# ScalarE instead of GpSimd multiplies the dense chain's x3 rows by 1 + eps

## The chip, the cores and the metric

One core of a Trainium2 chip. The metric is the time of one execution on the device, in microseconds; the kernel before was timed in three runs. The engines are TensorE (PE in the profile), VectorE (DVE), ScalarE (ACT), GpSimd (POOL) and SyncE (SP, which issues most DMAs).

## The reference

Four graph layers follow each other, each with a residual and a layer norm, on 50,000 nodes of 128 features and 12,500 edges:

```python
edge_index = jnp.stack([src, dst])
x = _layernorm(x + gcn(x, edge_index, ...))       # 3 layers of (h @ W)[src] * norm, summed by dst
x = _layernorm(x + gat(x, edge_index, ...))       # attention, 4 heads
x = _layernorm(x + mpn(x, edge_index, ...))       # 4 rounds of messages
x = _layernorm(x + gine(x, edge_index, edge_attr_128, ...))
# in the last one:
    msg = jax.nn.relu(h[src] + edge_attr)
    aggr = jax.ops.segment_sum(msg, dst, num_segments=n)
    z = (1.0 + eps) * h + aggr
    z = jax.nn.relu(_batchnorm(z @ W1, g1, b1))
    z = jax.nn.relu(_batchnorm(z @ W2, g2, b2))
    return z + h
```

`h` in the last layer is x3, the rows after the third layer norm. The change is about the product `(1.0 + eps) * h`.

## The kernel before

Most nodes receive no edge. For them the three first layers reduce to a chain of dense steps: the **dense chain**, which goes over all 50,000 nodes in 98 chunks of 512 rows (the last has 336). The nodes that edges reach are worked on by edge, in 25 groups of 512 edges, in **edge layers**: graph layers 0 to 2 (phase `gcn`), the attention layer (`gat`), message rounds 0 to 3 (`mpn`, 100 groups counted through) and the last layer (`gine`). From graph layer 1 on, a group fetches its source rows with four indirect DMAs on GpSimd, and no group of a layer can gather before the whole layer ahead of it is stored. A phase `src` does the dense chain for the edges' source rows at the start. All of this is in one block.

A dense chunk `k` passes these steps: `load` (SP), transposition `xT`, three products with ReLU (`h1` to `h3`), residual and statistics `res1` (VectorE), `norm1` (ScalarE), transposition, two products with ReLU and a projection (`g0`, `g1`, `gp`), `res2`, from chunk 24 on squares on GpSimd (`sq2`, L1009), `norm2` (ScalarE), `gain` (GpSimd, adds a constant row, L1294), a product `sp`, `res3`, `norm3` (ScalarE, L1042; its result is x3 in `dense_x`), and then `gram` (TensorE, L1423, a 129-column product per 128 rows), `store` (x3 to DRAM) and **`zeta`**: (1 + eps) times x3 into `dense_hidden`, which `zst` stores as `z_nodes`. Chunks use seven buffer slots, chunk k the slot k mod 7. Chunk k + 7 is loaded after `norm3` of chunk k and begins its first ReLU after both stores of chunk k.

The order of each engine's queue is made ahead by a planner, `timetable`: a list of steps, each with its engine, a cost in microseconds, a rank (lower goes first) and what it needs. It steps through time, gives each free engine the ready step of lowest rank and hands out PSUM banks. The orders are then fixed, and semaphores carry the dependencies. Edge steps have ranks from their layer and group; dense chunks from 39 on have ranks spread over attention, rounds and last layer; chunks 0 to 38 have rank 2000 + k, behind all others. Gathers on GpSimd have the rank of their group; `zeta`, `gain` and `sq2` have ranks of -5 and -6, ahead of every gather.

After the block come the batch-norm statistics, two scatters of the edge nodes' rows, the last layer's two products over all nodes, and the final normalisation.

## Time and profile before

| | |
|---|---|
| median of 3 runs | 3557.48 us (3545.75 to 3561.04) |
| the profiled execution, its own time | 3551.47 us |
| its span, first to last instruction | 3549.8 us |
| mean granted TensorE clock | 0.927 |
| busy: PE / DVE / ACT / POOL | 2851.2 / 2295.6 / 2177.6 / 2050.9 us |
| 98 multiplies by 1 + eps on GpSimd | 167.35 us |

The profile gives each engine's busy time and, for an idle stretch, what released it. The granted clock is the share of TensorE's full speed that it was allowed. The profile leaves buffer numbers out of the names, and calls `x3_table` x_table. As the order of every queue is fixed, the n-th instruction of a kind in the trace is the n-th in the order, and so a row can be given its chunk.

### The profile page before, as it was taken

How to read it: one execution, taken by the hardware profiler on the slowest of the kernel's cores; microseconds unless marked ns; L12 is line 12 of the kernel's file. 1: busy time of each engine (PE TensorE's matmuls, PEld its weight loads, DVE VectorE, ACT ScalarE, POOL GpSimd, SP SyncE). 2: the span in 40 equal slices, each digit the busy share in tenths (PEclk: the TensorE clock that was granted, in tenths of full speed). 3: DMA queues.
4: the chain of work that ended last, by engine and by line, in shares of the span. 5: the costliest groups of instructions: out<-in, count | busy, mean ns of one | idle time of the engine just before them, and what ended most of it. 6: DMA issues, size and time to landing. Idle time of an engine off the chain costs nothing. (4 is left out here: it accounts for less than half of the span.)

```text
span 3549.8 us, 51087 instructions
## 1 busy us (share of the span) xinstructions
PE 2851.2 (80%) x15142; PEld 2011.8 (57%) x15142; DVE 2295.6 (65%) x6279; ACT 2177.6 (61%) x4818; POOL 2050.9 (58%) x1911
## 2 busy tenths in 40 slices
PE   0298868899976867878788999999767649999897
PEld 0176645778855555555566766666545524444465
DVE  2767746556678687776886767767786522333488
ACT  0177658767644656656577777767766414444596
POOL 0178867758664665655647868787855747270000
PEclk9999989999988888988899999999988769999999
DMA  3175487667665212212126646566656754462398
GB/s 106 54 212 161 126 251 226 178 182 220 190 191 163 83 58 77 71 51 75 50 73 186 205 146 193 164 185 190 176 168 185 214 147 152 132 198 83 123 330 279
DMA packets 674259, 555.10 MB, mean 156 GB/s; under 512 B 60591, under 2 KB 550534, under 8 KB 673841
## 3 DMA queue, kind: packets, MB, share of 16 engines
q1 hardware_dynamic: 625988, 469.12, 43.5%
q0 software_dynamic: 48000, 82.71, 8.9%
q8 instruction: 128, 2.10, 0.2%
q14 instruction: 143, 1.17, 0.1%
HBM read 327.63 MB, written 233.32 MB: 158 GB/s over the span
## 5 line engine op out<-in xcount | busy, mean ns | idle before, releaser
L1055 POOL DMA_INDIRECT arena<-mpn_table,idx x400 | 431.2, 1078 | 116.4 <-issue 110.6
L1042 ACT ACTIVATE dense_x<-dense_rows,dense_shift,dense_rstd 128x128 f32<-128x128 f32 x880 | 360.1, 484 | 41.2 <-DVE dense_shift L1035 40.7
L650 PE MATMUL bank<-ident,arena 128*128 128x128 f32 x1700 | 266.4, 295 | 129.5 <-DMA arena<-mpn_table,idx 43.1
L1763 DVE TENSOR_TENSOR arena<-arena 128x512 f32<-128x512 f32 x350 | 285.6, 823 | 104.5 <-ACT arena L1578 66.9
L650 PEld LDWEIGHTS bank<-ident,arena 128*128 128x128 f32 x1700 | 211.2, 152 | 201.6 <-issue 128.0
L1572 ACT COPY arena<-bank 128x512 f32<-128x512 f32 x375 | 211.8, 582 | 151.8 <-PE bank L650 83.0
L1768 DVE TENSOR_TENSOR_SCAN arena<-arena 128x512 f32<-128x512 f32 x192 | 272.2, 1418 | 37.9 <-ACT arena L1578 19.9
L2265 ACT ACTIVATE hidden<-bank,bn 128x512 f32<-128x512 f32 x196 | 152.1, 776 | 210.5 <-PE bank L675 202.8
L662 PE MATMUL bank<-bias,ones_bf 128*128 128x512 bf16 (+1 forms) x519 | 205.6, 396 | 93.1 <-ACT dense_cols L1578 23.2
L2282 DVE BATCH_NORM_STATS2 ystat<-bank 128x6 f32<-128x512 f32 x98 | 68.3, 697 | 324.3 <-PE bank L675 324.3
L1055 POOL DMA_INDIRECT arena<-gcn_table,idx x200 | 191.9, 959 | 98.4 <-issue 65.7
L1290 POOL TENSOR_SCALAR dense_hidden<-dense_x,eps 128x512 f32<-128x512 f32 x98 | 167.3, 1709 | 104.3 <-ACT dense_x L1042 102.3
L675 PE MATMUL bank<-dense_cols,Wg 128*128 128x512 f32 x392 | 205.7, 633 | 18.8 <-ACT dense_cols L1572 13.0
L1572 ACT COPY dense_cols<-bank 128x512 f32<-128x512 f32 x294 | 167.4, 581 | 69.3 <-PE bank L650 67.5
L675 PE MATMUL bank<-hidden,V 128*128 128x512 f32 x392 | 192.8, 614 | 13.2 <-ACT hidden L2265 4.4
L999 DVE BATCH_NORM_STATS2 dense_st<-dense_rows 128x6 f32<-128x128 f32 x880 | 191.9, 281 | 7.6
L675 PE MATMUL bank<-z_cols,V 128*128 128x512 f32 x392 | 185.8, 596 | 2.4 <-ACT z_cols L2259 2.4
L1768 DVE TENSOR_TENSOR_SCAN arena<-arena,bank 128x512 f32<-128x512 f32 x96 | 122.0, 1270 | 98.1 <-PE bank L650 97.9
L1578 ACT ACTIVATE dense_hidden<-bank,cb 128x512 f32<-128x512 f32 x196 | 133.1, 683 | 77.0 <-PE bank L675 73.5
L1578 ACT ACTIVATE arena<-bank,cb 128x512 f32<-128x512 f32 x200 | 136.0, 684 | 59.0 <-PE bank L675 54.6
L1055 POOL DMA_INDIRECT arena<-in_x,src_i x100 | 96.5, 965 | 125.9 <-POOLq L532 97.0
L1763 DVE TENSOR_TENSOR arena<-arena,bank 128x512 f32<-128x512 f32 x225 | 147.9, 676 | 31.1 <-PE bank L667 28.3
(299 smaller groups left out, 7925.9 us busy)
## 6 DMA issues: line engine op xcount, KB each, us to landing
arena<-keep_row SPq DMA_DIRECT2D x225, 256.0 KB, 4.5
gcn_table<-arena SPq DMA_DIRECT2D x150, 256.0 KB, 3.5
mpn_table<-arena SPq DMA_DIRECT2D x150, 256.0 KB, 3.1
arena<-gcn_table SPq DMA_DIRECT2D x125, 256.0 KB, 4.0
arena<-mpn_table SPq DMA_DIRECT2D x100, 256.0 KB, 3.7
dense_rows<-in_x SPq DMA_DIRECT2D x97, 256.0 KB, 3.6
x_nodes<-dense_x SPq DMA_DIRECT2D x97, 256.0 KB, 3.9
z_nodes<-dense_hidden SPq DMA_DIRECT2D x97, 256.0 KB, 3.5
```

The lines of the kernel that those rows point to most:

```text
L650: ins = nc.tensor.transpose(bank[:, j * P:(j + 1) * P], src[0:P, j, :], ident[0:P, 0:P])
L662: nc.tensor.matmul(bank[0:P, 0:J * D].rearrange("p (j d) -> p j d", j=J), ones_bf[:, 0:P], bias3[:, row, :].unsqueeze(1).to_broadcast([128 ...
L675: ins = nc.tensor.matmul(bank[:, 0:C], w, cols[:, 0:C], start=(i == 0), stop=(i == len(parts) - 1))
L999: ins = nc.vector.bn_stats(st[:, j, :], rows_[0:P, j, :])
L1042: ins = nc.scalar.activation(to[0:P, j, :], rows_[0:P, j, :], ACTF.Identity, bias=shift[:, j:j + 1], scale=rstd[:, j:j + 1])
L1055: return nc.gpsimd.indirect_dma_start(out=to, out_offset=None, in_=frm, in_offset=bass.IndirectOffsetOnAxis(ap=index, axis=0))
L1290: nc.gpsimd.tensor_scalar(nm(dT1[u])[0:P, 0:J, :], dX[u][0:P, 0:J, 0:D], eps1[0:P, 0:1], None, ALU.mult).then_inc(S("zetas"), 1)
L1572: nc.scalar.copy(to, psum[b][:, 0:to.shape[1]]).then_inc(S(f"drained{b}"), 1)
L1578: nc.scalar.activation(to, psum[b][:, 0:to.shape[1]], ACTF.Relu, bias=bias).then_inc(S(f"drained{b}"), 1)
L1763: return nc.vector.tensor_tensor(out_, in0, in1, op)
L1768: return nc.vector.tensor_tensor_scan(summed(to), d0, d1, start, op0, op1)
L2265: ins = nc.scalar.activation((h0, h1)[c][u][:, 0:C], psum[b][:, 0:C], ACTF.Relu, bias=bn[:, b_t1 + c:b_t1 + c + 1], scale=bn[:, b_s1 + c:b ...
```

## The change

`zeta` goes from GpSimd's `tensor_scalar` to a Copy activation with a per-row scale on ScalarE. In the planner's list its cost becomes 0.6 instead of 1.3 and its rank that of its chunk instead of -5. The semaphores, the waits and the stores are the same.

```diff
@@ -740,7 +740,7 @@
             add((d, "norm3", k), "ACT", 1.7, rank, (d, "inv3", k))
             add((d, "gram", k), "PE", 0.95, rank, (d, "norm3", k))
             add((d, "store", k), "SP", 0.4, rank, (d, "norm3", k), lag=3.6)
-            add((d, "zeta", k), "POOL", 1.3, -5, (d, "norm3", k))
+            add((d, "zeta", k), "ACT", 0.6, rank, (d, "norm3", k))
             add((d, "zst", k), "SP", 0.4, rank, (d, "zeta", k), lag=3.6)
 
         for k in range(EG):
@@ -1074,7 +1074,7 @@
             for phase in ("dense", "src"):
                 for n, key in enumerate([key for key in order["POOL"] if key[0] == phase and key[1] == "gain"]):
                     gain_turn[phase, key[2]] = n + 1
-            zeta_turn = {key[2]: n + 1 for n, key in enumerate([key for key in order["POOL"] if key[1] == "zeta"])}
+            zeta_turn = {key[2]: n + 1 for n, key in enumerate([key for key in order["ACT"] if key[1] == "zeta"])}
             res3_turn = {key[2]: n + 1 for n, key in enumerate([key for key in order["DVE"] if key[0] == "src" and key[1] == "res3"])}
 
             with nc.Block() as block:
@@ -1284,11 +1284,6 @@
                             b, n = bank["dense", "gp", k][0]
                             pool.wait_ge(S(f"drained{b}"), n)
                             squares(pool, dG[u][0:P, 0:J * D], dT1[u][0:P, 0:J * D])
-                            return
-                        if step == "zeta":
-                            pool.wait_ge(S("normed"), turn["dense", "norm3", k])
-                            nc.gpsimd.tensor_scalar(nm(dT1[u])[0:P, 0:J, :], dX[u][0:P, 0:J, 0:D], eps1[0:P, 0:1], None,
-                                                    ALU.mult).then_inc(S("zetas"), 1)
                             return
                         pool.wait_ge(S("normed"), turn["dense", "norm2", k])
                         nc.gpsimd.tensor_tensor(nm(dT1[u])[0:P, 0:J, :], dX[u][0:P, 0:J, 0:D],
@@ -1606,6 +1601,11 @@
                     def dense(step, k):
                         u = k % UD
                         P, J = shape(k)
+                        if step == "zeta":
+                            act.wait_ge(S("normed"), turn["dense", "norm3", k])
+                            nc.scalar.activation(nm(dT1[u])[0:P, 0:J, :], dX[u][0:P, 0:J, 0:D], ACTF.Copy,
+                                                 scale=eps1[0:P, 0:1]).then_inc(S("zetas"), 1)
+                            return
                         if step == "h1r" and k >= UD:
                             act.wait_ge(S(f"dense_out{u}"), 32 * (k // UD))
                         if step == "norm1" and k >= UD:
```

The planner orders all engines anew. Three places follow.

GpSimd late in graph layer 0, before. `in_x,dst_g` are gathers of the groups' own rows, `node_slot,src_i` look-ups; L1290 is the multiply.

```order
L1055 DMA arena<-in_x,dst_g 128x128 x8
L1290 TENSOR_SCALAR dense_hidden0<-dense_x0,eps1 128x512
L1294 TENSOR_TENSOR dense_hidden1<-dense_x1,c_all 128x512
L1055 DMA arena<-in_x,dst_g 128x128 x4
L1294 TENSOR_TENSOR dense_hidden2<-dense_x2,c_all 128x512
L1055 DMA found<-node_slot,src_i 128x2 x4
L1290 TENSOR_SCALAR dense_hidden1<-dense_x1,eps1 128x512
L1055 DMA found<-node_slot,src_i 128x2 x4
L1290 TENSOR_SCALAR dense_hidden2<-dense_x2,eps1 128x512
L1055 DMA found<-node_slot,src_i 128x2 x12
```

And GpSimd there now.

```order
L1055 DMA found<-node_slot,src_i 128x2 x4
L1289 TENSOR_TENSOR dense_hidden0<-dense_x0,c_all 128x512
L1055 DMA arena<-in_x,dst_g 128x128 x4
L1055 DMA found<-node_slot,src_i 128x2 x8
L1289 TENSOR_TENSOR dense_hidden1<-dense_x1,c_all 128x512
L1055 DMA found<-node_slot,src_i 128x2 x4
L1289 TENSOR_TENSOR dense_hidden2<-dense_x2,c_all 128x512
L1055 DMA found<-node_slot,src_i 128x2 x28
```

The multiplies are gone between the gathers, and look-ups come sooner.

GpSimd at the end of the block, before; `x3_table` are the gathers of the last edge layer, four to a group.

```order
L1290 TENSOR_SCALAR dense_hidden4<-dense_x4,eps1 128x512
L1294 TENSOR_TENSOR dense_hidden5<-dense_x5,c_all 128x512
L1055 DMA arena<-x3_table,idx 128x128 x4
L1294 TENSOR_TENSOR dense_hidden6<-dense_x6,c_all 84x512
L1055 DMA arena<-x3_table,idx 128x128 x4
L1290 TENSOR_SCALAR dense_hidden5<-dense_x5,eps1 128x512
L1290 TENSOR_SCALAR dense_hidden6<-dense_x6,eps1 84x512
L1055 DMA arena<-x3_table,idx 128x128 x44
```

And now.

```order
L1055 DMA arena<-x3_table,idx 128x128 x4
L1289 TENSOR_TENSOR dense_hidden4<-dense_x4,c_all 128x512
L1289 TENSOR_TENSOR dense_hidden3<-dense_x3,c_all 128x512
L1055 DMA arena<-x3_table,idx 128x128 x24
L1009 TENSOR_TENSOR dense_hidden5<-dense_rows5 128x512
L1009 TENSOR_TENSOR dense_hidden6<-dense_rows6 84x512
L1289 TENSOR_TENSOR dense_hidden5<-dense_x5,c_all 128x512
L1009 TENSOR_TENSOR dense_hidden3<-dense_rows3 128x512
L1289 TENSOR_TENSOR dense_hidden6<-dense_x6,c_all 84x512
L1289 TENSOR_TENSOR dense_hidden3<-dense_x3,c_all 128x512
L1009 TENSOR_TENSOR dense_hidden3<-dense_rows3 128x512
L1289 TENSOR_TENSOR dense_hidden3<-dense_x3,c_all 128x512
```

Before, the last eleven groups were gathered with no dense chunk left. Now six are, and behind them come chunks of slots 5, 6 and 3, slot 3 twice.

ScalarE in the last edge layer, before, at two third normalisations (L1042, slots 2 and 3); L1021 is a standard deviation, L1739 and L1747 are steps of an edge group, L1051 is a second normalisation.

```order
L1042 ACTIVATE dense_x2<-dense_rows2,dense_shift2,dense_rstd2 128x128 x4
L1739 ACTIVATE arena<-arena 128x512
L1021 ACTIVATE dense_std0<-dense_mv0,std_eps 128x4
L1572 COPY dense_cols2<-bank6 128x512
L1042 ACTIVATE dense_x3<-dense_rows3,dense_shift3,dense_rstd3 128x128 x4
L1578 ACTIVATE dense_hidden2<-bank0,cb 128x512
L1051 ACTIVATE dense_x0<-dense_rows0,dense_rstd0 128x128 x4
```

And now, at slots 0 and 3.

```order
L1042 ACTIVATE dense_x0<-dense_rows0,dense_shift0,dense_rstd0 128x128 x4
L1021 ACTIVATE dense_std3<-dense_mv3,std_eps 128x4
L1606 ACTIVATE dense_hidden0<-dense_x0,eps1 128x512
L1567 COPY dense_cols1<-bank5 128x512
L1042 ACTIVATE dense_x3<-dense_rows3,dense_shift3,dense_rstd3 128x128 x4
L1606 ACTIVATE dense_hidden3<-dense_x3,eps1 128x512
L1747 ACTIVATE arena<-arena,last 128x128 x8
L1021 ACTIVATE dense_std1<-dense_mv1,std_eps 128x4
L1739 ACTIVATE arena<-arena 128x512
```

The multiply (L1606) stands right behind its normalisation or one row later. It does so for 65 of 98 chunks.

## Rows read from the trace of the kernel before

**Rows 1.** Busy time by stretch: PE, PEld, DVE, ACT, POOL, then clock, DMA share, GB/s.
```profile
157.70:783.90 626.20, 530.82 (x3245) 400.52 (x3245) 387.01 (x1599) 444.04 (x1096) 462.14 (x455) 0.96 0.68 195
783.90:954.50 170.60, 170.02 (x1190) 141.69 (x1189) 109.48 (x346) 115.91 (x306) 124.91 (x123) 0.99 0.69 201
954.50:1177.10 222.60, 160.95 (x905) 128.61 (x904) 178.61 (x643) 118.58 (x294) 125.68 (x123) 0.83 0.58 164
1177.10:1856.50 679.40, 542.73 (x2615) 379.83 (x2614) 524.92 (x919) 424.97 (x795) 403.74 (x343) 0.87 0.22 64
1856.50:2062.20 205.70, 189.38 (x1127) 140.90 (x1126) 149.58 (x395) 152.81 (x346) 156.22 (x137) 0.97 0.64 190
2062.20:2266.80 204.60, 187.59 (x1158) 142.28 (x1158) 150.05 (x406) 153.51 (x347) 158.44 (x137) 0.98 0.60 175
2266.80:2465.00 198.20, 182.16 (x1102) 135.21 (x1100) 141.00 (x364) 145.54 (x326) 155.88 (x136) 0.99 0.64 188
2465.00:2688.70 223.70, 164.36 (x860) 116.62 (x859) 178.01 (x562) 155.58 (x365) 137.21 (x123) 0.89 0.53 155
2688.70:2803.00 114.30, 87.32 (x576) 71.09 (x576) 76.35 (x218) 77.35 (x206) 88.77 (x82) 0.93 0.80 232
2803.00:2876.00 73.00, 40.34 (x182) 32.40 (x180) 30.90 (x35) 20.31 (x55) 39.81 (x41) 0.64 0.55 153
```

**Rows 2.** GpSimd in order of time, 2590 to 2900 us: start, us, what.
```profile
2622.87 0.94 POOL L1055 DMA_INDIRECT arena<-mpn_table,idx  x1 [0.30 <-issue]
...
2854.12 0.95 POOL L1055 DMA_INDIRECT arena<-x_table,idx  x1 [0.30 <-issue]
...
2880.56 0.10 POOL L2055 MEMSET small<- 128x2 f32 x1 [25.48 <-ACTq L2052]
```

**Rows 3.** Groups on GpSimd, 157.7 to 757.3 us: busy, mean ns, idle before.
```profile
L1290 POOL TENSOR_SCALAR dense_hidden<-dense_x,eps 128x512 f32<-128x512 f32 x14 | 22.2, 1585 | 3.5 <-ACT dense_x L1042 3.1
```

**Rows 4.** The same view, 783.9 to 937.1 us (graph layer 1's gathers).
```profile
L1290 POOL TENSOR_SCALAR dense_hidden<-dense_x,eps 128x512 f32<-128x512 f32 x9 | 14.2, 1578 | 4.2 <-ACT dense_x L1042 4.0
```

**Rows 5.** The same view, whole span.
```profile
L1290 POOL TENSOR_SCALAR dense_hidden<-dense_x,eps 128x512 f32<-128x512 f32 x97 | 165.8, 1710 | 104.3 <-ACT dense_x L1042 102.3
```

**Rows 6.** Waits of GpSimd and of TensorE, 1856.5 to 2688.7 us: total, times, longest.
```profile
POOL dense_hidden L1290 <- ACT dense_x L1042: 42.6, 10, 16.2
PE bank L650 <- DMA arena<-mpn_table,idx: 43.1, 25, 5.0
```

**Rows 7.** Groups on ScalarE, by form, whole span.
```profile
L1739 ACT ACTIVATE arena<-arena 128x512 f32<-128x512 f32 x25 | 15.6, 623 | 20.6 <-DVE arena L1763 20.6
...
L1705 ACT ACTIVATE arena<-arena,cb 128x512 f32<-128x512 f32 x25 | 18.0, 719 | 20.0 <-POOL arena L1341 20.0
...
L2409 ACT ACTIVATE kept_rows<-kept_rows,bn 128x512 f32<-128x512 f32 x53 | 42.2, 809 | 7.6 <-PEq L2300 7.6
```

**Rows 8.** TensorE in order of time, 2755 to 2770 us.
```profile
2759.05 0.60 PE L650 MATMUL bank<-ident,arena 128*128 128x128 f32 x4
...
2759.49 1.02 PE L675 MATMUL bank<-dense_cols,Wg 128*128 128x512 f32 x2
...
2761.68 1.06 PE L1547 MATMUL bank<-arena 128*128 128x129 f32 x8
...
2769.00 1.05 PE L667 MATMUL bank<-Wi,dense_cols 128*128 128x128 f32 x8
```

**Rows 9.** Groups on ScalarE again: the table load ahead of Exp.
```profile
L1695 ACT ACT_TABLE_LOAD x24 | 30.8, 1283 | 10.0 <-POOL arena L1332 9.5
```

**Rows 10.** GpSimd in order of time: chunks 38 and 87 at the multiply.
```profile
2281.33 2.52 POOL L1290 TENSOR_SCALAR dense_hidden<-dense_x,eps 128x512 f32<-128x512 f32 x1
...
2661.22 1.56 POOL L1290 TENSOR_SCALAR dense_hidden<-dense_x,eps 128x512 f32<-128x512 f32 x1 [8.76 <-ACT dense_x L1042]
```

**Rows 11.** Groups on VectorE, by form, whole span.
```profile
L1763 DVE TENSOR_TENSOR arena<-arena 128x512 f32<-128x512 f32 x350 | 285.6, 823 | 104.5 <-ACT arena L1578 66.9 <-POOL arena L1277 23.5 <-DMA arena<-x_table,idx 5.2
L1763 DVE TENSOR_TENSOR arena<-arena,bank 128x512 f32<-128x512 f32 x225 | 147.9, 676 | 31.1 <-PE bank L667 28.3
```

## The prediction

> **What bounds the kernel now.** I read the profile in four steps: busy time by stage, then what GpSimd does in each stage, then who waits, then the end of the block in order of time. The block that the change touches runs from 157.7 to about 2880 us of the span; what follows it (some 670 us) has the same instructions before and after, so the whole prediction is about when this block ends.
>
> The stages in [rows 1] are cut at the first gather of each edge layer: the start with graph layer 0, graph layers 1 and 2, the attention layer, message rounds 0 to 3, and the last edge layer, which is cut once more at 2803, where the last dense chunk is done. Added up over these ten rows no engine is full: TensorE is busy 2256 us of 2718, VectorE 1926, GpSimd 1853, ScalarE 1809. By stage it is sharper. Graph layer 1 has TensorE busy in 170.0 of 170.6 us, and rounds 0 to 2 in 182 to 189 of 198 to 206, at a granted clock of 0.97 or more. The attention layer keeps TensorE only 80% busy, at 0.87. After 2803 nothing is over 56% busy, and the clock is 0.64: there the gathers of the last edge layer run alone, until 2854, and the block's successor starts at 2880.6 [rows 2].
>
> GpSimd's 58% hides that an indirect DMA of 0.95 us is followed by 0.30 us in which it waits for nothing shown [rows 2]. One costs 1.25 us, so the 400 of the start take 500 of the 599 us between 157.7 and 757.3. Together with its adds GpSimd has no room there. In that stretch stand 14 of the multiplies, 22.2 us, and 3.1 us of waiting for ScalarE's rows ahead of them [rows 3]. In graph layer 1 it is nine, 14.2 us, and 4.0 us of waits [rows 4].
>
> **The change part by part.** *Removed from GpSimd:* 98 multiplies, mean 1710 ns [rows 5], 167 us in all, and 102 us in which GpSimd stood in its queue waiting for ScalarE's third normalisation. Behind such a wait stand the gathers. In the message rounds and the gap after them these waits are 42.6 us, while TensorE waited 43.1 us for gathered rows [rows 6].
>
> *Added to ScalarE:* 98 Copy activations of 128x512 from SBUF with one per-row scale. The trace has no such form. Without pointers the shape takes 623 ns, with a bias pointer 719, with scale and bias 809 [rows 7]. I take 720, the form with one pointer, and keep 620 and 810 as ends: 71 us, between 61 and 79. The chunk of 84 rows changes nothing. The Trainium skill, "ScalarE: Activation LUTs", in the section on what a table load costs, prices an activation without pointers at 186 ns plus 0.833 ns per column and each pointer at 93 ns; as an estimate this is 706 ns, or 69 us in all.
>
> *Moved by the planner.* The multiply's cost and rank are in the table that orders all engines, so everything shifts. I count from the two orders how many dense chunks have passed their add of the constant row when an edge layer issues its first gather. Before: 15, 26, 33, 47, 59, 72, 83, 91 for graph layers 1 and 2, attention, rounds 0 to 3, and the last layer. Now: 13, 21, 28, 46, 57, 67, 78, 85. The edge layers come earlier relative to the dense chunks, and 13 instead of 7 chunks are left for the last layer, whose second part is nearly idle now.
>
> What a chunk costs TensorE: a message group takes 0.60 (transposes), 1.02, and about 1.27 us (1.05 and the bias ahead of it) [rows 8], 2.9 in all. Rounds 0 to 2 have 559 us for 75 groups and 36 chunks: (559 - 75 x 2.9) / 36 = 9.5 us a chunk.
>
> The sum by stage:
> Start: GpSimd is the limit, 22.2 + 3.1, take 25 earlier. Graph layer 1: 14.2 + 4.0, take 18; TensorE, its other limit, has three chunks less, 28 us. Graph layer 2: seven chunks as before, nothing. Attention: 18 chunks instead of 14 cost between 0 and 38 us, since TensorE has 137 us idle there; take 19, less four table loads of 1.28 us [rows 9] that the new order doesn't have: 14 later. Rounds 0 to 2: 32 chunks instead of 36, 38 us earlier. ScalarE's added work is covered by its idle time, a quarter of these stages; where it delays a PSUM drain it counts, and I take a tenth of some 60 us, 6 later (the end without cover is all of it, 61). Round 3 then starts 62 us earlier (25 + 18 - 14 + 38, less 5), at 2403. Round 3 itself has one chunk less: 5 earlier. The last layer starts about 66 earlier, at 2623.
>
> The end of the block is another sum. Chunks share seven buffer slots, and chunk k + 7 can't load before chunk k has been normalised for the third time. The first 39 chunks have the lowest priority, and chunk 38 (slot 3) is left behind; after it 45, 52, 59, 66, 73, 80, 87 and 94 have to follow one by one. Before, chunk 38 reaches its multiply at 2281 and chunk 87 at 2661: seven steps of 54.3 us [rows 10]. There was slack, as chunk 38 stood after 51 message groups. In the new order it stands after 75, chunk 45 after 88, and chunk 94 after the last edge group. So: chunk 38 at 2403; chunk 45 thirteen groups later, at 7 us (8.2 in round 0, 6.3 in round 3 by its last gather at 2622.9): 2494; seven more steps. For these I take 50 us each, a little under the 54.3, because the last of them run beside less; 4 us for the last store. 2494 + 350 + 4 = 2848, against 2881. The other bound of the last layer is TensorE: 13 x 9.5 for the chunks and 25 groups of two transposes and the Gram product, 25 x (0.60 + 0.60 + 1.06) [rows 8], 181 us, 195 at 93% busy: 2623 + 195 = 2818, and 4. The serial slot ends later, so it sets the end: **33 us earlier**.
>
> Against the profiled execution (3551.5 us with a span of 3549.8) that is 3518. It lay 6 us under the median of the three timed runs, so I give 3557.5 - 33 = 3524.
>
> **VectorE gets nothing in this sum.** Its operation with both inputs in SBUF takes 823 ns on average, with one in PSUM 676 [rows 11], and some of this excess of about 51 us falls beside the multiply, whose own mean is above its usual 1.58. The Trainium skill, "SBUF — State Buffer", in "SBUF: two separate sides", says that VectorE with two SBUF inputs and a GpSimd operation that reads SBUF exclude each other. By that rule part of the 51 us comes back, and it is the fourth rival below.
>
> **The rivals.**
> First, the relief upstream is eaten by the slot that runs serially: seven steps of the old 54.3 us end at 2494 + 380 + 4 = 2878. 3 us earlier, 3554. For it speaks that the step was measured with the engines as full as they will be; against it that the last steps come when little else runs. 0.22, with small mixtures of gains and losses.
> Second, the other side: slower. Chunk 38 comes late. If fewer chunks save nothing in rounds 0 to 2 (the gathers' ring and ScalarE hold the pace instead) then only 25 + 18 stand against 14 and 5, round 3 starts at 2441, and the old step gives 2441 + 91 + 380 + 4 = 2916: 35 later, 3592. It decides where 2465 less the gain, plus 91, seven steps and 4, passes 2881: with steps of 50 if round 3 starts less than 29 us earlier, with steps of 54.3 if less than 59. ScalarE at 73% to 75% busy in these rounds speaks for it, TensorE at 92% with a nearly full clock against. 0.23.
> Third, the serial slot is quick (45 us or less a step: 2494 + 315 + 4 = 2813) and TensorE ends the block at 2822: 59 earlier, 3498. 0.15.
> Fourth, VectorE's excess comes back on the path, a third of it to half: 17 to 25 us on top, 3503. VectorE is 71% to 80% busy from graph layer 2 on, so mostly it isn't the one waited for. 0.05.
> That the edit does nothing can be excluded: the orders differ on all engines.
>
> **How the numbers follow.** My forecast has 0.35, its own range is 3505 to 3539. Faster by over 0.5% (18 us, about what a measurement of this kernel can tell from no change): forecast, third and fourth, 0.55. Within 0.5%: the first, 0.22. Slower: the second, 0.23. The range goes from a little below the third with attention's extra chunks free, 3480, to the second, 3592.
>
> **What would show it.** The first gather of graph layer 1 at about 759 (783.9 before), of the attention layer at 1134, of round 3 at 2403, of the last layer at 2623. The multiply on ScalarE at about 720 ns, and ScalarE's total up by 71 us. After chunk 45 seven third normalisations of slot 3 at 50 us, the last of them ending the block at about 2848, while the edge groups are done before. No stretch like that after 2803, with the clock at 0.64. It is wrong if round 3 starts less than 29 us earlier, if the serial steps take over 54, or if TensorE's waits for ScalarE's drains grow by more than the 43 us of waits for gathers shrink.

## The result

The changed kernel takes **3473.86 us**, median of 4 runs (3472.98 to 3475.22); the kernel before, on the same chip, 3559.18. The ratio is 0.9766, 95% interval 0.9748 to 0.9783: 83 us faster (85 between the medians), where 33 were forecast, and below the range's lower end of 3480.

The profiled execution has a span of 3473.5 us. Part 1 of its page:

```profile
PE 2826.7 (81%) x15142; PEld 1994.2 (57%) x15142; DVE 2271.3 (65%) x6279; ACT 2230.6 (64%) x4912; POOL 1887.1 (54%) x1813
```

GpSimd (POOL) has 164 us less than the 2050.9 of before, ScalarE (ACT) 53 us more than 2177.6 (70 for the multiplies, less 5 for four fewer table loads; the other 12 are not taken apart). The span's 76 us are, seen from TensorE, 52 of idle time (647 instead of 699) and 24 of busy time, at a higher mean clock.

By stretch, cut at the same events as [rows 1] (PE, PEld, DVE, ACT, POOL busy, then clock, DMA share, GB/s; the last two rows are cut at 2740, just after the last gather, and the block goes on to 2802.6):

```profile
157.70:770.00 612.30, 522.82 (x3070) 397.06 (x3071) 365.41 (x1505) 427.90 (x1049) 434.38 (x438) 0.92 0.68 195
770.00:927.30 157.30, 157.30 (x1147) 135.21 (x1146) 106.88 (x346) 111.87 (x293) 104.08 (x109) 1.00 0.74 213
927.30:1145.30 218.00, 152.53 (x862) 117.77 (x860) 172.33 (x617) 119.33 (x287) 109.16 (x112) 0.87 0.57 164
1145.30:1801.30 656.00, 543.19 (x2785) 381.64 (x2785) 537.38 (x1019) 456.05 (x874) 390.44 (x337) 0.92 0.24 71
1801.30:1995.00 193.70, 178.85 (x1073) 134.68 (x1074) 137.67 (x367) 147.44 (x326) 133.14 (x121) 0.96 0.67 195
1995.00:2174.70 179.70, 169.73 (x1032) 125.63 (x1031) 129.50 (x341) 145.17 (x321) 132.01 (x122) 0.99 0.65 192
2174.70:2359.50 184.80, 167.27 (x1014) 125.72 (x1012) 134.60 (x338) 137.22 (x307) 134.51 (x123) 0.97 0.68 193
2359.50:2583.10 223.60, 166.49 (x883) 116.25 (x883) 178.64 (x565) 162.26 (x376) 124.40 (x113) 0.92 0.58 164
2583.10:2740.00 156.90, 136.53 (x885) 109.10 (x885) 115.07 (x319) 123.59 (x314) 120.37 (x120) 0.94 0.82 235
2740.00:2800.00 60.00, 37.02 (x216) 29.36 (x215) 24.59 (x79) 32.74 (x86) 7.08 (x7) 0.82 0.21 65
```

Beside [rows 1] the attention layer (fourth row) stands out: 656.0 instead of 679.4 us, with 170 more matmul records in it, 2785 against 2615. TensorE is busy the same 543 us. Busy time multiplied by the granted clock is, as an estimate, 500 us at full speed against 472: the added chunks are there, and the higher clock (0.92 of full speed as a mean over its two levels of 1.2 and 2.4 GHz, where 0.87 stood) kept them from adding busy time. What made the stage shorter is 24 us less idle time. The last layer lost: from its first gather to the end of the block 219.5 us, 191.9 before.

The end of the block, GpSimd in order of time:

```profile
2737.26 0.94 POOL L1055 DMA_INDIRECT arena<-x_table,idx  x1 [0.30 <-issue]
...
2788.97 1.18 POOL L1289 TENSOR_TENSOR dense_hidden<-dense_x,c_all 128x512 f32<-128x512 f32 x1 [2.65 <-ACT dense_x L1051]
2802.59 0.10 POOL L2055 MEMSET small<- 128x2 f32 x1 [12.44 <-POOLq L2045]
```

The last gather is 117 us earlier than in [rows 2], the end 78. The 64 us between are chunks 87 and 94 of slot 3 (chunks 96 and 97 are done beside 87). On ScalarE, in order of time, their multiplies beside those of chunks 38 and 45:

```profile
2407.01 0.71 ACT L1606 ACTIVATE dense_hidden<-dense_x,eps 128x512 f32<-128x512 f32 x1
...
2469.56 0.72 ACT L1606 ACTIVATE dense_hidden<-dense_x,eps 128x512 f32<-128x512 f32 x1
...
2758.86 0.72 ACT L1606 ACTIVATE dense_hidden<-dense_x,eps 128x512 f32<-128x512 f32 x1
...
2798.36 0.72 ACT L1606 ACTIVATE dense_hidden<-dense_x,eps 128x512 f32<-128x512 f32 x1
```

The multiply by form (busy, mean ns, idle before), and VectorE's two forms of [rows 11]:

```profile
L1606 ACT ACTIVATE dense_hidden<-dense_x,eps 128x512 f32<-128x512 f32 x97 | 69.7, 721 | 1.5
```

```profile
L1763 DVE TENSOR_TENSOR arena<-arena 128x512 f32<-128x512 f32 x350 | 288.8, 832 | 80.6 <-ACT arena L1573 48.4 <-POOL arena L1277 16.7 <-DMA arena<-x_table,idx 7.8
L1763 DVE TENSOR_TENSOR arena<-arena,bank 128x512 f32<-128x512 f32 x225 | 148.4, 678 | 31.6 <-PE bank L667 27.7 <-PE bank L675 1.0
```

And the waits that answer to [rows 6], 1801.3 to 2583.1 us (total, times, longest):

```profile
POOL dense_hidden L1009 <- DVE dense_rows L1763: 69.3, 11, 19.7
POOL dense_hidden L1289 <- ACT dense_x L1051: 39.8, 8, 14.1
PE bank L650 <- DMA arena<-mpn_table,idx: 25.5, 14, 5.6
```

Before, in the stretch of [rows 6], GpSimd had two more such waits beside its 42.6 us ahead of the multiply:

```profile
POOL dense_hidden L1009 <- DVE dense_rows L1763: 31.1, 5, 18.7
POOL dense_hidden L1294 <- ACT dense_x L1051: 25.7, 6, 15.9
```

So GpSimd still waits in its queue for dense rows as long as before, 109 us against 99. The wait went to the other dense steps, the gain (L1289, before L1294) and above all the squares (L1009). TensorE's waits for gathered rows fell from 43.1 to 25.5 us.

### The profile page after: what moved, and what is told of

It reads as the page before. It is cut to its first block and busy times, and to the rows that moved or that the text cites. A ratio compares the mean times of both kernels' runs of the same rounds, so it can differ in the third digit from the quotient of the medians.

```text
span 3473.5 us, 51081 instructions
## 1 busy us (share of the span) xinstructions
PE 2826.7 (81%) x15142; PEld 1994.2 (57%) x15142; DVE 2271.3 (65%) x6279; ACT 2230.6 (64%) x4912; POOL 1887.1 (54%) x1813
## 5 line engine op out<-in xcount | busy, mean ns | idle before, releaser
L1042 ACT ACTIVATE dense_x<-dense_rows,dense_shift,dense_rstd 128x128 f32<-128x128 f32 (+1 forms) x880 | 359.7, 485 | 26.9 <-DVE dense_shift L1035 26.1
L650 PE MATMUL bank<-ident,arena 128*128 128x128 f32 x1700 | 258.9, 291 | 77.8 <-DMA arena<-mpn_table,idx 25.5
L1768 DVE TENSOR_TENSOR_SCAN arena<-arena 128x512 f32<-128x512 f32 x192 | 262.5, 1367 | 51.5 <-ACT arena L1573 27.1
L662 PE MATMUL bank<-bias,ones_bf 128*128 128x512 bf16 x519 | 205.7, 396 | 86.1 <-ACT dense_cols L1573 21.7
L999 DVE BATCH_NORM_STATS2 dense_st<-dense_rows 128x6 f32<-128x128 f32 (+1 forms) x880 | 191.9, 281 | 7.6
L1289 POOL TENSOR_TENSOR dense_hidden<-dense_x,c_all 128x512 f32<-128x512 f32 x98 | 121.2, 1239 | 132.3 <-ACT dense_x L1051 93.0
L1573 ACT ACTIVATE dense_hidden<-bank,cb 128x512 f32<-128x512 f32 (+1 forms) x196 | 133.1, 682 | 65.7 <-PE bank L675 64.0
L650 PE MATMUL bank<-ident,dense_x 128*128 128x128 f32 x784 | 125.7, 288 | 54.0 <-ACT dense_x L1042 30.2
```

Of the source, the lines that this page charges most:

```text
L650: ins = nc.tensor.transpose(bank[:, j * P:(j + 1) * P], src[0:P, j, :], ident[0:P, 0:P])
L662: nc.tensor.matmul(bank[0:P, 0:J * D].rearrange("p (j d) -> p j d", j=J), ones_bf[:, 0:P], bias3[:, row, :].unsqueeze(1).to_broadcast([128 ...
L999: ins = nc.vector.bn_stats(st[:, j, :], rows_[0:P, j, :])
L1042: ins = nc.scalar.activation(to[0:P, j, :], rows_[0:P, j, :], ACTF.Identity, bias=shift[:, j:j + 1], scale=rstd[:, j:j + 1])
L1289: nc.gpsimd.tensor_tensor(nm(dT1[u])[0:P, 0:J, :], dX[u][0:P, 0:J, 0:D], c_all[0:P, :].unsqueeze(1).to_broadcast([P, J, D]), ALU.add).then ...
L1573: nc.scalar.activation(to, psum[b][:, 0:to.shape[1]], ACTF.Relu, bias=bias).then_inc(S(f"drained{b}"), 1)
```

## The experiments

The change has two parts that can be taken apart: the engine that multiplies, and the written order that the planner makes from the new row of its table. Runs e1 to e4 cross them. All ratios are to the kernel before on the same chip. A difference in us is one of medians where nothing else is said; the ratio can give a few us more or less.

**e1: the old order, the multiply on ScalarE.** The planner gets its old row, and the multiplies are then moved:

```diff
-            add((d, "zeta", k), "ACT", 0.6, rank, (d, "norm3", k))
+            add((d, "zeta", k), "POOL", 1.3, -5, (d, "norm3", k))
...
+        order["POOL"] = [key for key in order["POOL"] if key[1] != "zeta"]
+        for k in range(NG):
+            order["ACT"].insert(order["ACT"].index(("dense", "norm3", k)) + 1, ("dense", "zeta", k))
```

> The order of before on all engines; only the multiply moves, to ScalarE right behind its third normalisation. Theory A (GpSimd's time and its waits pay, whatever the order): most of the gain of the change, 50 us or more, is here. Theory B (the new order pays: fewer dense chunks ahead of the edge layers, more in the last one): the four last-layer gathers with nothing beside them stay, the block's end is at most 25 us earlier, mostly from the start.

3525.64 us, ratio 0.9932 (0.9907 to 0.9957): 29 us faster by the medians, 24 by the ratio, nearer to theory B's 25 than to theory A's 50. But it did not come from the start, as B had it. That stage moved by only 1.3 us (first gather of graph layer 1 at 782.6), so in this order GpSimd's fullness wasn't its limit.

**e2: the new order, the multiply on GpSimd**, issued at the place in its queue where the planner let it begin on ScalarE (`timetable.began` is a note of each step's start, which the planner now keeps):

```diff
-            add((d, "zeta", k), "POOL", 1.3, -5, (d, "norm3", k))
+            add((d, "zeta", k), "ACT", 0.6, rank, (d, "norm3", k))
...
+        order["ACT"] = [key for key in order["ACT"] if key[1] != "zeta"]
+        order["POOL"] = sorted(order["POOL"] + [("dense", "zeta", k) for k in range(NG)], key=timetable.began.get)
```

> The order of the change on all engines; the multiply stays on GpSimd, put into its queue where the planner began it on ScalarE. Theory A: near the time of before, within 15 us, or slower. Theory B: 50 us or more faster than before.

3562.16 us, ratio 1.0026 (1.001 to 1.0041). The new order alone gains nothing, which is what theory A said. At this order the engine is worth 88 us (92 by the ratios), at the old one 29 (24), so neither theory holds by itself: engine and order act together. The four profiled executions, by stage, in us:

| stage | before | e1: old order, ScalarE | e2: new order, GpSimd | after |
|---|---|---|---|---|
| to the first gather of graph layer 1 | 783.9 | 782.6 | 780.9 | 770.0 |
| graph layers 1 and 2 | 393.2 | 392.5 | 384.6 | 375.3 |
| attention | 679.4 | 670.1 | 670.9 | 656.0 |
| rounds 0 to 2 | 608.5 | 592.4 | 587.7 | 558.2 |
| round 3 | 223.7 | 219.1 | 234.6 | 223.6 |
| last layer, to the end of the block | 191.9 | 191.6 | 231.3 | 219.5 |

With GpSimd multiplying, the new order gains 41 us up to round 3 and gives back 50 in round 3 and the last layer, where it leaves more chunks. Freeing GpSimd in it gains 65 us up to round 3 and 23 behind. Attention in e1 and in e2, in the columns of the table by stretch:

```profile
1175.10:1845.20 670.10, 531.97 (x2617) 373.66 (x2616) 521.21 (x922) 433.58 (x808) 377.17 (x331) 0.88 0.22 65
1165.50:1836.40 670.90, 547.30 (x2799) 386.35 (x2800) 543.19 (x1025) 446.56 (x860) 422.74 (x353) 0.91 0.24 70
```

**e3 and e4: the multiply over one column of 128**, on GpSimd in the old order and on ScalarE in the new one (127 of 128 columns are left out). The line of e3; in e4 the same two ranges change in the activation:

```diff
-                            nc.gpsimd.tensor_scalar(nm(dT1[u])[0:P, 0:J, :], dX[u][0:P, 0:J, 0:D], eps1[0:P, 0:1], None,
+                            nc.gpsimd.tensor_scalar(nm(dT1[u])[0:P, 0:J, 0:1], dX[u][0:P, 0:J, 0:1], eps1[0:P, 0:1], None,
```

> The kernel before, its multiply on GpSimd over 1 column of 128 (its z rows are then not multiplied). The waits for ScalarE's rows stay in GpSimd's queue, its work goes. If GpSimd's work is the price, it is near the first experiment; if its queue's waits are, it stays within 15 us of before while the first is faster.

3525.22 us, ratio 0.9922 (0.9895 to 0.9949), the time of e1. The multiply keeps this row:

```profile
L1290 POOL TENSOR_SCALAR dense_hidden<-dense_x,eps 128x4 f32<-128x4 f32 x98 | 46.6, 476 | 136.2 <-ACT dense_x L1042 134.6
```

So 121 of its 167 us of work are taken out, and its waits have even grown, from 102 to 135 us. In the old order GpSimd's *work* is what the gain of e1 is; that the multiply still stands in the queue, and waits there, costs nothing that these intervals show.

> The changed kernel with the multiply on ScalarE over 1 column of 128 (its z rows are not multiplied). It gives the price of ScalarE's added work, 98 times about 0.43 us, 42 us in all: 5 us or less if idle time covers it, as the prediction had it, up to 40 without cover.

3468.77 us, ratio 0.976 (0.9727 to 0.9794): 5 us from the kernel after, intervals overlapping.

```profile
L1606 ACT ACTIVATE dense_hidden<-dense_x,eps 128x4 f32<-128x4 f32 x97 | 29.0, 301 | 1.5
```

Of ScalarE's 70 us of multiplies 41 are taken out, and these cost nothing that the intervals show. The other 29 remain in the kernel and are not tested.

**e9: e2 with one column** separates GpSimd's work from its queue in the new order.

> The new order with the multiply on GpSimd, at the same places in its queue and behind the same waits as in the run of the new order with GpSimd (3562), but over one column of each 128 (127 of 128 columns are left out), some 50 to 100 ns instead of 1672: GpSimd's queue and waits as there, its work gone. Theory W (GpSimd's 164 us of work is what the new order can't bear): as the kernel after, 3470 to 3485. Theory Q (the multiply's turn in the queue, where it waits 102 us for the third norm with gathers behind it, is what costs): stays near 3562, 3535 or more. In the old order the same change of one column on GpSimd was worth as much as moving the multiply away, 29 us, so W is the likelier.

3489.55 us, ratio 0.982 (0.979 to 0.9849): 73 us faster than e2. The multiply's rows in e2 and in e9 (busy, mean ns, idle before):

```profile
L1294 POOL TENSOR_SCALAR dense_hidden<-dense_x,eps 128x512 f32<-128x512 f32 x98 | 163.8, 1672 | 104.7 <-ACT dense_x L1046 102.2
L1294 POOL TENSOR_SCALAR dense_hidden<-dense_x,eps 128x4 f32<-128x4 f32 x98 | 40.5, 415 | 105.1 <-ACT dense_x L1046 102.6
```

One column took 415 ns, not the 50 to 100 expected, so 123 of the 164 us of work are gone, and they were worth the 73 us. What is left to the kernel after, 16 us (19 by the ratios), is the turn in the queue together with the 40 us of work still there. The waits, as long as in [rows 5], cost little. Waiting time ahead of an instruction is not its price.

**e5 to e8: the serial slot, and how much an order is worth.** One rule of the planner is changed: chunks 35 to 38 lose the lowest priority and are spread like the later ones, just ahead of chunk 39. No chunk is then left behind the last gathers.

```diff
-            d, rank = "dense", 2000 + k if k < NG * 2 // 5 else GE + (k - NG * 2 // 5) * (EG + ME + EG) / (NG - NG * 2 // 5)
+            d, rank = "dense", 2000 + k if k < 35 else GE + (k - NG * 2 // 5) * (EG + ME + EG) / (NG - NG * 2 // 5)
```

The expectations of e5, e6, e8, e10, e11, e17 and e18 word this the wrong way round ("at the lowest rank"): 2000 + k is the lowest priority, and only chunks 0 to 34 keep it (0 to 30 in e11 and e18).

> The kernel after, with one planner rule changed: dense chunks 35 to 38 too are held at the lowest rank (they were spread by rank with the later ones), so all the work is the same and only the written order differs. In that order slot 3's chunks no longer come one behind the other at the end: chunk 94's multiply stands well before the last of the last layer's gathers on GpSimd, and the last two chunks in line are 96 and 97, at gathers 84 and 88 of 100, where the kernel after has 87 and 94 behind all of them. Theory 1 (slot 3's chain of chunks sets the end of the kernel after, and costs it the 64.4 us from the last gather to the end of the block, against 25.5 before): the chain goes, from the last gather to the end some 25 to 30 us, so 35 us faster than the kernel after, near 3440, ratio to before 0.967. Theory 2 (the last layer is bound by the work still to do, and the chain only fills the time): last gathers come later by what the chain loses, time as the kernel after, 3465 to 3480. Theory 3 (the time is scattered by small differences of order, 20 us either way, whatever the rule is for): anywhere in 3440 to 3510, with several stages' lengths differing from the kernel after by 5 us or more.

3472.08 us, ratio 0.9753 (0.9737 to 0.977): the kernel after to within 2 us, though the last gather ends at 2789.3 instead of 2738.2 and only 14.3 us follow it. Taking the two serial chunks off the end gained nothing: attention has two more chunks and takes 701.6 instead of 656.0 us, round 3 has four more and takes 246.5 instead of 223.6, and the last layer is 56 us shorter. The time is what theory 2 said; theory 1, that the chain costs the kernel after some 35 us, fell here.

> The kernel before (multiply on GpSimd, ahead of everything ready there) with only the planner rule changed: chunks 35 to 38 at the lowest rank too. The kernel before already has its last dense chunk at gather 52 of the last layer's 100; with the rule it goes to 68. If the order of the planner without the chain is what makes a kernel faster (theory 3 of the run before, or an order that is good by itself), this one gains 20 us or more with GpSimd still doing the multiply. If the freed GpSimd work is needed for the gain (each chunk that is moved forward needs GpSimd's time before the gathers there), it stays within 10 us of before, 3545 to 3565.

The same line in the kernel before: 3515.8 us, ratio 0.9887 (0.9871 to 0.9904). **42 us from one rule, with the multiply still on GpSimd.** Attention takes 639.1 instead of 679.4 us, with 14 gains in it in both. A part of the 40 us is work that lies elsewhere now: TensorE has 43 matmul records less there (2572), about what one chunk has (the kernel after has 170 more for four). Graph layer 2 and round 0 are 9 and 8 us longer, with one chunk more each, and round 3 is 12 shorter with four less.

> The kernel after, with the planner told that the multiply takes 0.5 instead of 0.6 on ScalarE; all work the same, the written order differs: no chain of slot 3 at the end here either (97 at gather 88 of 100), one chunk fewer at attention's end and two more at the start of graph layer 2's stage. Theory 1 (the chain costs 35 to 40): as the run with chunks 35 to 38 at the lowest rank, 3435 to 3450. Theory 3 (small differences of order scatter the time): differs from that run by 15 us or more.

0.5 instead of 0.6 in the changed row: 3489.02 us, ratio 0.9806 (0.9789 to 0.9822). A tenth of a microsecond in the table costs 15, and the run lies 17 from e5, as theory 3 had it.

> The order of the run with the planner rule changed (chunks 35 to 38 at the lowest rank, no chain at the end), but the multiply is issued on GpSimd, at the place in its queue where the planner had it begin on ScalarE. With the chain still in it, the new order with GpSimd multiplying took 3562. If the chain hides what the new order brings, this gives back its 35 to 40 us: 3522 to 3530, and freeing GpSimd is then worth about the 80 that it is worth with the chain. If the new order is worth nothing without the freed GpSimd, 3550 to 3560.

e5's order with GpSimd multiplying: 3570.66 us, ratio 1.0033 (1.0016 to 1.0049), 99 slower than e5 and slower than either expectation.

**e10: e6's order with the multiply moved to ScalarE**, as in e1.

> The fastest order found so far with GpSimd multiplying (that of before with chunks 35 to 38 at the lowest rank: 3516) with only the multiply moved to ScalarE, right behind the third norm of its chunk; the rest of the order untouched. If freeing GpSimd is worth the same 29 us in any order that was planned with GpSimd's multiply: 3487. If it is worth 80 to 100 in an order without slack on GpSimd, as in the two new orders: 3420 to 3440, which would beat the kernel after. If this order's gain and the freed GpSimd are the same gain: 3510 to 3516.

3484.51 us, ratio 0.9804 (0.9788 to 0.982): by the ratios 29 to 30 us faster than e6. So freeing GpSimd is worth 29 (24 by the ratio) and about 30 in the two orders that the planner made with the multiply on GpSimd, 88 and 99 in the two that it made for ScalarE, in which GpSimd was loaded against the plan.

**e11 and e12: two more orders with ScalarE** (rank rule at 31; cost 1.0).

> The kernel after with chunks 31 to 38 at the lowest rank: another order of the same work, for how far the order alone scatters the time. So far three such orders with the multiply planned on ScalarE gave 3474, 3472 and 3489, two with GpSimd 3558 and 3516. Theory S (an order alone moves the time by 20 us either way about a mean that the engine sets, near 3478 for ScalarE): 3458 to 3500. Theory 1 in its first form, that the chain at the end of the kernel after costs it: it fell, since without the chain attention or the last layer took the 35 us.

3482.26 us, ratio 0.9797 (0.9781 to 0.9814).

> The kernel after with the planner told that the multiply takes 1.0 instead of 0.6 on ScalarE (it takes 0.72 there): three chunks of slot 3 in line behind the last gathers instead of two. Theory S (the order alone scatters the time by 20 us about 3478): 3458 to 3500. If the chain at the end does cost in proportion to its length: some 50 us more, 3500 to 3525.

3505.44 us, ratio 0.9865 (0.9836 to 0.9895). Three chunks of slot 3 stand behind the last gather, which is 8 us earlier than in the kernel after, and from it to the end of the block it is 108.5 us instead of 64.4. The kernel is 32 us slower; as other stages differ too, this prices the third chunk only roughly.

**e13 to e15: more orders with GpSimd**, to see where before stands among them. Only the planner's row differs: cost 1.7, cost 1.0, or the chunk's rank instead of -5.

> The kernel before with the planner told that the multiply takes 1.7 us on GpSimd, which is what it takes, instead of 1.3: all work the same, another order. Theory L (before is a slow one among its own planner's orders, and an order moves the time by 20 us either way about a mean that lies 30 us above ScalarE's 3484): 3495 to 3535. Theory M (the new order comes with the move: orders planned with GpSimd's multiply lie near 3554 and the one of 3516 was the lucky one): 3540 to 3570.

3536.91 us, ratio 0.995 (0.9934 to 0.9966), between the two theories.

> The kernel before with the planner told that the multiply takes 1.0 us on GpSimd instead of 1.3: all work the same, another order. Theory L: 3495 to 3535. Theory M: 3540 to 3570. If it is a matter of what the planner knows of GpSimd's load, this one, which underrates it, is slower than the one with 1.7.

**3721.37 us**, ratio 1.0472 (1.0455 to 1.049), which neither theory had. GpSimd in order of time shows it:

```profile
2771.83 0.94 POOL L1055 DMA_INDIRECT arena<-x_table,idx  x1 [0.31 <-issue]
...
2791.69 1.56 POOL L1290 TENSOR_SCALAR dense_hidden<-dense_x,eps 128x512 f32<-128x512 f32 x1 [9.52 <-ACT dense_x L1042]
...
2833.66 1.56 POOL L1290 TENSOR_SCALAR dense_hidden<-dense_x,eps 128x512 f32<-128x512 f32 x1 [7.91 <-ACT dense_x L1042]
...
3038.75 1.56 POOL L1290 TENSOR_SCALAR dense_hidden<-dense_x,eps 128x512 f32<-128x512 f32 x1 [8.28 <-ACT dense_x L1042]
3044.64 0.10 POOL L2055 MEMSET small<- 128x2 f32 x1 [4.33 <-POOLq L2045]
```

The gathers end 82 us *earlier* than in the kernel before. Behind them stand seven chunks of slot 3 (52 to 94), one at a time: six steps in 247 us, 41 us each. That stretch, in the columns of the table by stretch:

```profile
2772.00:3041.00 269.00, 139.33 (x482) 90.02 (x481) 50.15 (x181) 70.29 (x162) 27.24 (x22) 0.60 0.08 23
```

> The kernel before with the multiply on GpSimd planned by the rank of its chunk, as the other steps are and as the kernel after plans it on ScalarE, instead of ahead of everything that is ready (-5). Theory L: 3495 to 3535. Theory M: 3540 to 3570. If the rank is what the new order owes its time to, it is the fastest of the three, 3510 or less.

3680.4 us, ratio 1.0359 (1.0337 to 1.0381), again neither. The start is 84 us longer (first gather of graph layer 1 at 867.5). GpSimd there:

```profile
726.48 0.94 POOL L1055 DMA_INDIRECT found<-node_slot,src_i  x1 [0.30 <-issue]
727.55 11.34 POOL L1290 TENSOR_SCALAR dense_hidden<-dense_x,eps 128x512 f32<-128x512 f32 x7
...
867.51 1.03 POOL L1055 DMA_INDIRECT arena<-gcn_table,idx  x1 [0.16 <-issue]
```

By their rank seven multiplies, as many as there are slots, stand behind the start's last look-up. A later chunk begins its first ReLU only when the product of the chunk seven before it is stored, so none can go on. ScalarE's wait for that store, between 442 and 867 us, and the stretch from 600 to 720 us, in which TensorE does nothing:

```profile
ACT dense_hidden L1578 <- DMA z_nodes<-dense_hidden: 96.0, 1, 96.0
```

```profile
600.00:720.00 120.00, 0.00 (x0) 0.00 (x0) 0.00 (x0) 11.37 (x36) 89.99 (x95) 0.51 0.13 29
```

**e16: cost 0.7 with ScalarE.**

> The kernel after with the planner told 0.7 instead of 0.6 for the multiply on ScalarE, which is what it takes (0.72). All work the same, another order. An order moves the time by 20 us either way about 3484: 3464 to 3505; no order so far was under 3472.

3499.22 us, ratio 0.983 (0.9806 to 0.9855). The true duration in the table gives no better order than the wrong one.

**e17: e14 with the rank rule of e5**, which takes its chain away.

> The kernel before with the planner told 1.0 for the multiply on GpSimd (3721 us, seven chunks of slot 3 alone behind the last gathers, 41 us each) and, in addition, chunks 35 to 38 at the lowest rank: no chunk is left behind the last gathers. Theory C (the chain of slot 3 is what the 3721 is made of; it is harmless only as long as one or two links stand behind the last gathers): the chain's 270 us after the last gather become some 27, and the chunks are done under the gathers instead, which then end later than 2772, by 6 or 7 us for each of seven chunks: end near 2850, 3510 to 3550. If the order is bad for another reason: 3600 or more.

3536.56 us, ratio 0.9946 (0.9925 to 0.9967), as theory C had it: 185 us back. The last gather is at 2849.7 and the block ends at 2872.1. The long chain was the cause.

**e18: one more order with ScalarE** (cost 0.9, rule at 31).

> The kernel after with the planner told 0.9 for ScalarE's multiply and chunks 31 to 38 at the lowest rank: an order without a chain, 79 gains passed when round 3's gathers start (78 in the kernel after), the last one at gather 88 of 100. Theory S (an order without a long chain moves the time by 20 us about 3484): 3464 to 3505. It is the fastest one, under 3472, only if the early chunks count by themselves.

3485.98 us, ratio 0.981 (0.9776 to 0.9843). None of the orders tried beats the kernel after: e5 is level with it.

What the runs say together, by orders that the planner made for the engine that multiplies:

| multiply on | us |
|---|---|
| ScalarE, 7 orders (after, e5, e7, e11, e12, e16, e18) | 3472 to 3505, mean 3487 |
| GpSimd, without e14 and e15 (before, e6, e13, e17) | 3516 to 3559, mean 3537 |
| GpSimd, chain of seven (e14), buffers held at the start (e15) | 3721, 3680 |

Of the 83 us, 24 to 29 are GpSimd's freed work in an unchanged order (e1, e3). The other 55 to 59 come with the other order, and only once GpSimd is free (e2). A gain of nearly that size is to be had from an order without the move: 42 us by e6's rule, and 41 by the same rule on top of the move (e10 against e1).

The kernel before is the slowest of its four, 22 us over their mean; the kernel after lies 13 under its family's. The two means are 50 apart, so as an estimate some 35 of the 85 us between the medians are which two orders happened to be compared. It is a rough one. Single orders lie up to 19 and 22 us from these means, and the family of four leaves out e14 and e15, with which its mean is 3592. The row's rank changed with the engine too: ScalarE at rank -5 was not planned, and on GpSimd the chunk's rank gave the stall of e15.

## Why the prediction was wrong

**The start: wrong in its reason.** "GpSimd is the limit, take 25 earlier." It came 13.9 earlier: 3.0 of it by the new order with GpSimd still multiplying (e2), 10.9 by the freed engine in that order. In the old order, with the multiplies gone or nearly gone, it is only 1.3 (e1) and 3.4 (e3). 500 us of gathers in 599 is full in a sum, but in the old order something else held the pace; what, no run shows.

**Graph layers 1 and 2:** 13.3 and 4.6 shorter, where 18 and 0 were said: 18 in sum, but by luck. The reason given, 14.2 + 4.0 us off GpSimd, gained 0.5 in the old order (e1). Of the 18, 9 come by the order alone (e2) and 9 by the freed engine in it.

**Attention: the step that failed.** "Four more chunks cost 19, less table loads: 14 later." It was 23 *shorter*. The sum took TensorE's time as fixed and asked what more it had to do, and credited neither the other order nor GpSimd's freed time. Crossed, the stage shows both: the new order with GpSimd multiplying makes it 8.5 us shorter, four more chunks included (e2), and the freed engine takes off another 15 in the new order and 9 in the old (e1). The clock goes with the order and not with the engine: 0.87 and 0.88 in the old one, 0.91 and 0.92 in the new, with TensorE 79% to 80% busy in the old and 82% to 83% in the new. This one term is off by 37 us, where the last layer's start was missed by 40 (2583 instead of 2623); the errors of the others nearly cancel. How much an order can do here, with the multiply not moved, e6 shows: 40 us, one chunk's work less included. Which of its waits makes the old order slow I did not isolate.

**Rounds 0 to 2:** 32 chunks for 36 were to give 38, less 5. They gave 50, in two parts that the sum didn't have apart: the new order with GpSimd multiplying takes 588 us instead of 608 (e2), so the four chunks less gave 21 and not 38, and with ScalarE it takes 558, 30 more for the freed engine (16 in the old order, e1). I had credited GpSimd's relief only where GpSimd looked full.

**ScalarE's toll: right as far as tested.** 721 ns a multiply, 720 said. The 6 us for drains are in keeping with e4, where 41 of the 70 us gone gave 5 us by the medians and 2 by the ratios. The Trainium skill, "ScalarE: Activation LUTs", in its section on what a table load costs, leads to 706 ns as an estimate; the trace's row is 2% above.

**The end: right in its place, mis-sized, and not the cause.** Chunk 38 reached its multiply at 2407 (2403 said), which is luck: round 3 began at 2359.5, 44 us earlier than said, and the chunk was normalised at 2366, but in the new order its multiply stands behind 82 message groups and not the 75 of its normalisation. Chunk 45 reached its own at 2470 (2494 said, 24 too late), and the seven steps took 329 us, 47.0 each (350 and 50 said, 21 too much). The block ended at 2803 instead of 2848; the parts account for all 45. The chain did stand alone at the end, and the edge groups were done before it, as foreseen. But e5 without it takes as long. As a *sum* the chain gave the end of the block; as an *explanation* it failed, since taking it away moves the same work into the stages ahead. From the last gather to the end it is 14 to 30 us without a chain, 64 with two chunks (no cost, e5), 108 with three (e12, 32 us over the kernel after, in another order) and 272 with seven (e14; 185 us, by e17).

**The rivals.** The first (3554) and second (3592) are out: rounds 0 to 2 did get shorter, and none of the seven steps took over 53.7 us. The third, a quick serial slot, was the nearest: 45 us a step or less was its condition, 47 was measured, but its 3498 left out the earlier start of the last layer. The fourth, VectorE's excess, is out: two SBUF inputs took 832 ns, 823 before. At one order, with GpSimd multiplying and without, they took 823 and 811 (before, e1), 818 and 832 (e2, after), 811 and 821 (e8, e5), so nothing steady came back.

The trace of before says why, taken instruction by instruction. 267 of the 350 operations ran beside no arithmetic of GpSimd's and took 686 ns on average; 59 ran beside its two-input operations and no multiply and took 1417; 24 touched a multiply and took 880. The Trainium skill, "SBUF — State Buffer", in "SBUF: two separate sides", has VectorE with two SBUF inputs and a GpSimd operation that reads SBUF exclude each other. The 686 and 1417 ns agree with it. But of the 48 us above 686 ns only some 5 stood beside multiplies, 24 x (880 - 686) ns, and in the kernel after 65 operations ran beside GpSimd's arithmetic and took 1469: the excess had another partner, and it stayed.

The range was too narrow on this side because each unknown was bounded within the old interleaving. The forecast had no term for the order as such. Over the orders tried it spreads the time by 33 us with ScalarE and 43 with GpSimd, and by 184 and 143 over the mean in e14 and e15.

## What to carry to other kernels

When a planner or scheduler writes the order, an edit's effect is two effects: cross them (new engine in the old order, old engine in the new order) before explaining either, and time a few orders made by the smallest changes of the table, since they give the scatter against which the gain has to be read. A stage in which no engine is full and the clock is lowered can't be priced by adding work to an engine; bound it by what a better and a worse order does there. Slots that are reused in strict turn make a chain: if its steps take 40 to 50 us, count how many stand alone at the end, and look at what holds the buffer, a late store too.

## What was not expected of the hardware

A dense chunk alone takes 41 us (e14), while beside other work it was charged 9.5 us of TensorE: that stretch has TensorE 52% busy at a granted clock of 0.60, near the lower of its two levels, where the densely filled stages have 0.96 to 1.00. Serial work has both against it, the latency of its steps and a low clock; how much of the 41 us is the clock, no run separates. And 135 us of one engine's waiting in its queue, with gathers behind it, were worth nothing that shows in one order (e3 against e1) and 103 us at most 16 to 19 in another (e9 against the kernel after), while 121 and 123 us of its work were worth 29 and 73. VectorE's operation with two SBUF inputs took 686 ns beside none of GpSimd's arithmetic and 1417 beside its two-input operations.
